# A decoder's last feed-forward stage: rounding to the 4-bit grid in three VectorE passes, and the input tiles quantised in groups of 1, 2, 3 and 2

## The diff under test

The rounding of the normalised values takes three VectorE passes where it took four: one pass on the raw bits makes the (negative) exponent, scaled, and two passes each take a maximum and then add or subtract. The sign of the values is turned in the product ahead of it. The eight input tiles are grouped as 0, 1-2, 3-5 and 6-7. VectorE quantises the first two groups ahead of the second half of the normalisation, the third after hidden(0), the fourth after hidden(1). TensorE's order becomes inputs(0), up(0), inputs(1), up(1), down(0), inputs(2), up(2), down(1), inputs(3), up(3), down(2) and so on, and ScalarE's order follows.

```diff
--- before.py
+++ after.py
@@ -44,6 +44,7 @@
 W_TASKS = 8
 FB = FW // W_TASKS
 X_TILES = 3
+X_FIRST = (0, 1, 3, 6)
 QB = 16
 EPS = 1e-5
 QK_SCALE = HD ** -0.5
@@ -73,7 +74,8 @@
 
 NUDGE = 1.0 - 2.0 ** -24
 HALVES = 1.5 * 2.0 ** 22
-EXPONENT = 0x7F800000
+TWO_OR_FOUR = 0x40800000
+TIMES_HALVES = 22 << 23 | 1 << 22
 
 
 def wait(eng, sem, count):
@@ -280,9 +282,10 @@
         VALUE_TILES = (0, TT, TT + B)
 
         ROWS_LOADED = (16 * 3, 16 * 4, 16 * 4)
-        x_groups = [slice(t * D, min(TT, t + X_TILES) * D) for t in range(0, TT, X_TILES)]
-
-        fp4_tasks = [("x", 0), ("x", 1), ("h", 0), ("x", 2)] + [("h", t) for t in range(1, TT)]
+        x_tiles = [range(t, end) for t, end in zip(X_FIRST, X_FIRST[1:] + (TT,))]
+        x_groups = [slice(r.start * D, r.stop * D) for r in x_tiles]
+
+        fp4_tasks = [("x", 0), ("x", 1), ("h", 0), ("x", 2), ("h", 1), ("x", 3)] + [("h", t) for t in range(2, TT)]
         quantised = lambda *task: W_TASKS + fp4_tasks.index(task) + 1
         V_EARLY = 6
         mark = {}
@@ -736,16 +739,16 @@
 
             def inputs(g):
                 pe.wait_ge(quant_ready, quantised("x", g))
-                for t in range(g * X_TILES, min(TT, (g + 1) * X_TILES)):
+                for t in x_tiles[g]:
                     transpose_tile(lambda c: xq[:, t * D + c * P:t * D + (c + 1) * P])
-                mark["inputs"] = ar.n
+                mark["inputs", g] = ar.n
 
 
             mark["silu"], mark["glu"], mark["hq_used"] = [], [], []
 
             def up(t):
-                if t % X_TILES == 0:
-                    pe.wait_ge(act_free, mark["inputs"])
+                if t in X_FIRST:
+                    pe.wait_ge(act_free, mark["inputs", X_FIRST.index(t)])
                 mark["silu"].append(ar.n + 1)
                 mark["glu"].append(dr.n + 2)
                 for n in range(2):
@@ -769,12 +772,13 @@
                 to_dve(emit)
 
             inputs(0)
-            for t in range(TT):
+            up(0)
+            inputs(1)
+            for t in range(1, TT):
                 up(t)
-                if t < 2:
+                down(t - 1)
+                if t < 3:
                     inputs(t + 1)
-                if t:
-                    down(t - 1)
             down(TT - 1)
 
 
@@ -1171,19 +1175,18 @@
                 sync()
                 step(dve.reciprocal(inverse, scale))
                 sync()
-                step(dve.scalar_tensor_tensor(blocks(dst[:, 0:n]), blocks(src), NUDGE, over_blocks(inverse),
+                step(dve.scalar_tensor_tensor(blocks(dst[:, 0:n]), blocks(src), -NUDGE, over_blocks(inverse),
                                               ALU.mult, ALU.mult))
 
             def quant_round(xn, big, signal=dve_step):
 
                 sync()
-                step(dve.tensor_scalar(big.bitcast(U32), xn.bitcast(U32), EXPONENT, None, ALU.bitwise_and))
+                step(dve.tensor_scalar(big.bitcast(U32), xn.bitcast(U32), TWO_OR_FOUR, TIMES_HALVES,
+                                       ALU.bitwise_and, ALU.bitwise_or))
                 sync()
-                step(dve.tensor_scalar(big, big, 1.0, HALVES, ALU.max, ALU.mult))
+                step(dve.scalar_tensor_tensor(xn, big, HALVES, xn, ALU.max, ALU.add))
                 sync()
-                step(dve.tensor_tensor(xn, xn, big, ALU.add))
-                sync()
-                dve.tensor_tensor(xn, xn, big, ALU.subtract).then_inc(signal, 1)
+                dve.scalar_tensor_tensor(xn, big, HALVES, xn, ALU.max, ALU.subtract).then_inc(signal, 1)
                 steps.n += signal is dve_step
 
             def quant_finish(dst, n):
@@ -1293,12 +1296,12 @@
                 tasks[0] += 1
 
             def inputs(g):
-                dve.wait_ge(x_ready, 4 * TT + min(TT, (g + 1) * X_TILES))
+                dve.wait_ge(x_ready, 4 * TT + x_tiles[g].stop)
                 quantise(x[:, x_groups[g]])
 
             inputs(0)
+            inputs(1)
             layernorm_end(4, add_bank)
-            inputs(1)
 
             def glu(t):
                 for n in range(2):
@@ -1318,6 +1321,8 @@
                     inputs(2)
                 if t + 1 < TT:
                     hidden(t + 1)
+                if t == 0:
+                    inputs(3)
                 add_bank(t)
             layernorm_start(finish)
             layernorm_end(5, finish, ahead=3)
@@ -1507,12 +1512,13 @@
                     emptied(act.activation(sgate[t % 2][:, n * (FI // 2):(n + 1) * (FI // 2)],
                                            bank()[:, 0:FI // 2], ACT.Silu))
 
-            for t in range(TT):
+            gates(0)
+            inputs(1)
+            for t in range(1, TT):
                 gates(t)
-                if t < 2:
+                wide(hqT.rearrange("p (c n) -> p c n", c=FC))
+                if t < 3:
                     inputs(t + 1)
-                if t:
-                    wide(hqT.rearrange("p (c n) -> p c n", c=FC))
                 if t == TT - 2:
                     roots(5, 0)
             wide(hqT.rearrange("p (c n) -> p c n", c=FC))
```

## What the kernel has to compute

```python
def fp4_quant_dequant(x):                      # BLOCK = 16, along the last dim
    xb = x.reshape(shape[:-1] + (shape[-1] // BLOCK, BLOCK))
    scale = jnp.max(jnp.abs(xb), axis=-1, keepdims=True) / 6.0
    scale = jnp.maximum(scale, jnp.float32(1e-12))
    xn = xb / scale
    idx = jnp.searchsorted(_MID, jnp.abs(xn))  # midpoints of 0 .5 1 1.5 2 3 4 6
    q = _GRID[idx] * jnp.sign(xn) * scale
    return q.reshape(shape)

def _L1_ffn_ref(x, w_gate, w_up, w_down):      # 256 -> 704 -> 256
    gate = fp4_linear(x, w_gate)               # both operands quantised
    y = fp4_linear(x, w_up)
    h = jax.nn.silu(gate) * y
    return fp4_linear(h, w_down)
...
x = _layernorm(x + _L1_ffn_ref(x, ...), axis=-1)
```

## Baseline

| | |
|---|---|
| median of 3 runs | 1065.94 us (1065.51 to 1069.66) |
| the profiled execution's own time | 1066.52 us |
| its span | 1064.7 us, mean granted clock 0.896 |
| TensorE matmul busy | 897.7 us, 84% |
| VectorE busy | 703.7 us, 66% |
| ScalarE busy | 432.9 us, 41% |
| GpSimd busy | 138.9 us, 13% |
| 474 to 540 us (weights quantised between the experts' blocks) | TensorE busy in all of it, clock 1.00 |
| last part of the decoder | about 953 us to the end |

### Profiler output for the unedited kernel

The page is one execution under the profiler, slowest core; times in us unless marked ns, Lnnn a source line. Parts: engine busy times, 40 slices in busy tenths (PEclk is TensorE's granted clock), DMA queues, the critical chain, the costliest instruction groups (busy, mean ns, idle before and its releaser), DMA issues. The chain is left out here.

```text
span 1064.7 us, 12023 instructions
## 1 busy us (share of the span) xinstructions
PE 897.7 (84%) x4054; PEld 407.6 (38%) x4054; DVE 703.7 (66%) x1154; ACT 432.9 (41%) x832; POOL 138.9 (13%) x170
## 2 busy tenths in 40 slices
PE   6988898999999879799999524999686799965995
PEld 2565552222222245366667400222232122233663
DVE  4677787788888254136732695887466788659675
ACT  0200411588888933122221311777512177742122
POOL 2200230000000012300000750000123000012111
PEclk9986996799999988899999855999788599998898
DMA  8770268000023373211110265011121001110001
GB/s 279 203 239 10 48 156 161 8 3 8 23 73 110 98 283 139 74 40 50 41 49 30 80 145 176 9 26 26 55 76 49 9 10 25 25 35 1 1 1 40
DMA packets 73718, 77.52 MB, mean 73 GB/s; under 512 B 23239, under 2 KB 59529, under 8 KB 73001
## 3 DMA queue, kind: packets, MB, share of 16 engines
q1 hardware_dynamic: 71868, 72.45, 23.7%
q0 software_dynamic: 1792, 4.33, 1.3%
HBM read 40.08 MB, written 10.17 MB: 47 GB/s over the span
## 5 line engine op out<-in xcount | busy, mean ns | idle before, releaser
L1008 DVE TENSOR_REDUCE negmax<-row_banks 128x1 f32<-128x1024 f32 (+1 forms) x256 | 301.2, 1217 | 74.7 <-PE row_banks L530 74.7
L530 PE MATMUL row_banks<-arena 100*128 100x512 bf16 (+1 forms) x512 | 211.6, 434 | 47.6 <-DMA arena<-parts 24.2
L542 PE MATMUL act_bank<-arena 99*128 99x512 bf16 x512 | 193.5, 392 | 18.8 <-DMA arena<-max_scr 12.9
L530 PEld LDWEIGHTS row_banks<-arena 100*128 100x128 bf16 (+1 forms) x512 | 48.0, 102 | 219.1 <-DVE negmax L1008 155.4
L316 PE MATMUL row_banks<-arena,parts 128*128 (+1 forms) x324 | 92.3, 425 | 0.5 <-ACT parts L1362 0.5
L1407 ACT ACTIVATE pool<-act_bank,maskbias 128x512 f32<-128x512 f32 x128 | 81.3, 687 | 15.4 <-PE act_bank L542 15.0
L542 PEld LDWEIGHTS act_bank<-arena 99*128 99x128 bf16 x512 | 49.1, 99 | 100.2 <-ACT pool L1407 29.5
L1407 ACT ACTIVATE xT<-act_bank,maskbias 128x512 f32<-128x512 f32 x128 | 80.7, 690 | 10.7 <-PE act_bank L542 10.2
L1407 ACT ACTIVATE pool<-act_bank 128x512 f32<-128x512 f32 x128 | 70.3, 598 | 27.5 <-PE act_bank L542 27.2
L1407 ACT ACTIVATE xT<-act_bank 128x512 f32<-128x512 f32 x128 | 70.2, 606 | 17.7 <-PE act_bank L542 17.6
L553 PE MATMUL out_bank<-pool,arena 128*32 128x512 f32 x512 | 70.2, 621 | 0.4
(11 more groups left out here) (218 smaller groups left out, 1218.9 us busy)
## 6 DMA issues: line engine op xcount, KB each, us to landing
arena<-parts SPq DMA_DIRECT2D x144, 128.0 KB, 2.4
arena<-in_w SPq DMA_DIRECT2D x26, 512.0 KB, 6.2
arena<-parts SPq DMA_DIRECT2D x24, 256.0 KB, 7.7
arena<-wmat SPq DMA_DIRECT2D x28, 128.0 KB
xs_scr<-in_zeros SPq DMA_DIRECT2D x1, 2944.0 KB, 12.6
parts<-xs_scr SPq DMA_DIRECT2D x23, 128.0 KB, 2.1
ys_scr<-pool SPq DMA_DIRECT2D x23, 128.0 KB, 1.7
arena<-in_table SPq DMA_DIRECT2D x4, 512.0 KB, 7.5
```

The source lines that it names most:

```text
L530: last = pe.matmul(row_double[double % 2][:, half * 512:(half + 1) * 512], qstack[0:row_rows, u * T + t * P:u * T + (t + 1) * P], kstack[0 ...
L542: pe.matmul(act_bank[n % NS][:, :], kstack[0:KROWS - 1, keys_at(u, k * P, P)], qstack[0:KROWS - 1, u * T:(u + 1) * T], start=True, stop=Tr ...
L1008: dve.tensor_reduce(negmax[:, d * columns:(d + 1) * columns], row_double[n % 2].rearrange("p (c n) -> p c n", c=columns), X_AXIS, ALU.max, ...
```

## On the chip

Change in run time: -0.55%.

The changed kernel took 1061.73 us, median of 11 runs (1058.77 to 1064.38), against 1066.65 us for the kernel before (1065.51 to 1071.11, 11 runs). The ratio is 0.9945, 95% interval 0.993 to 0.996, so 0.55% or 5.9 us less. The profiled execution took 1060.86 us, its span is 1059.1 us, mean granted clock 0.898. The two medians lie 4.9 us apart. One of those, at 2190.08 us, was a slow run and is in no ratio.

A forecast was written before the change was run, and what follows sets the result against it. TensorE was taken to set the last part's pace from about 984 us on, with its earlier waits and the chain behind its last tile on the path. -7.5 + 1.3 - 0.5 = -6.7 us gave 1059.3 us, between 1056.3 and 1064.0.

The forecast's parts named there:

- The main step: Last part, TensorE: with down(0) ahead of inputs(2), up(2) starts near 985.2 instead of 992.70 us, 7.5 us earlier.
- the wait costs twice: TensorE before down(0): 5.82 us idle, then clock 0.62, where its twelve matmuls take 5.73 us against 3.05 for down(1).
- The start of down(0) and of up(2): TensorE, last part: down(0) starts near 978.0 us and up(2) near 985.2, with inputs(2) between them taking about 2.
- What inputs(3) gives back: TensorE, last part: the transposes of inputs(3) now come later and give back 1.3 us.
- The chain behind the last tile: End of the last part: the chain is shorter by the one saved pass, -0.5 us.
- The weights' quantisation: Where weights are quantised: passes are saved, but TensorE is busy throughout, so no gain.
- what the passes are worth: VectorE: the extra pass that goes is 0.53 us per hidden tile; 0.5 us counted behind the last tile.
- a bit pass of 0.89 us: VectorE: a two-operation bit pass costing 0.89 us instead of 0.53 would alone only take the 0.5 us back.

## Looking back

### Why the prediction was right, and which steps were not

The forecast was 1059.3 us with a sum of -6.7 us; the kernel took 1061.73 us, by the ratio 5.9 us less than before (4.9 by the medians), and in the trace the last part, from VectorE's first block maximum of the inputs to its last normalised tile, is 6.8 us shorter (109.0 to 102.2 us). The main step held. That the total came out so close is in part luck, since the passes brought more and the new groups cost more than it counted, and the two nearly cancel. In what follows inputs(g) is the transposes of input group g on TensorE, up(t) the gate and up products of tile t, hidden(t) VectorE's work on its hidden tile, down(t) its transposes and down product.

**Main cause.** TensorE takes the down product of tile 0 ahead of the transposes of the next input group. Before, the hidden tile 0 was ready at 979.0 us, but TensorE stood idle for 5.82 us until 983.72, as the input group came first in its order; then the product took 5.73 us. With this order alone, and neither the passes nor the groups, the last part took 102.5 us, which is 6.55 of the 6.8 us, and the kernel 1060.97 us (ratio 0.9924, 0.9897 to 0.9951, 4 runs). The passes and groups that the title names are not needed for it.

**Two halves of that cause.** The forecast said that the wait costs twice, as idle time and as a low clock behind it. That held. From 980 to 990 us the granted clock was 0.62 (0.51 over the product itself), where it is 1.00 now, and the product took 3.05 us instead of 5.73. Filling the wait with 5.4 us of unneeded matmuls, in the old order, made the part 3.4 us shorter (105.6 us) and the kernel 0.25% (0.9952 to 0.9998). So about half of the gain is the clock, and the rest is the idle time. With the order alone up(2) starts 8.0 us earlier: 3.4 are the clock, and 4.6 are about the 4.7 us for which the finished tile had lain. About 1.0 us of it returns where down(1) now waits for its own hidden tile, and 0.4 at the end. The Trainium skill, "TensorE: Matmul & The Clock Gate", section "What's actually happening", describes the clock gate as throttled by default and released by activity, with 1.2 and 2.4 GHz as its states; the trace agrees (granted clock 0.51 and 1.00, with 5.73 and 3.05 us for the same twelve matmuls).

**The start of down(0) and of up(2).** Forecast 24.95 us into the part for the first and 32.15 for the second (978.0 and 985.2 less 953.05); measured 25.21 and 32.06. Inside that, inputs(2) came 0.7 us later than forecast and its transposes took 1.2 us, not 2; the two errors cancelled. Of the 0.98 us for which TensorE waits for that group, 0.4 is a small VectorE pass that took 0.61 us instead of 0.19 while GpSimd worked (last section).

**What inputs(3) gives back.** Forecast 1.3 us. Between up(2) and up(4) the gain fell from 7.6 to 6.1 us, so 1.5: 1.0 for the transposes and 0.5 where down(2) now waits for its hidden tile. The term was right in size, but half explained.

**The chain behind the last tile.** Forecast -0.5 us. From the start of up(4) to the end the changed kernel took 49.89 us instead of 50.54: 0.65 less. TensorE's wait for the last hidden tile fell from 3.17 to 2.61 us, so 0.56 is the pass; the rest is the last product, which happened to run 0.08 us faster.

**The weights' quantisation.** Forecast nothing. The experts' blocks follow each other at 5.82 us in both traces, 127.09 us for the same 22 of them, with TensorE busy throughout: right.

**The step that failed: what the passes are worth.** The forecast counted the saved pass at the first hidden tile and behind the last one, 0.5 us each, and said that a bit pass of 0.89 us would only take 0.5 back. But with the new groups VectorE is full (9.6 of 10 us from 980 us on) and has four input groups, with their passes, ahead of hidden(2), so that each pass moves TensorE's start. With the fourth pass put back in the changed kernel, the part took 105.7 us: 3.4 more, of which 1.3 are a clock that fell ahead of up(2). In the old kernel, the passes alone took 3.1 us off the part in the trace and 0.24% (2.5 us) off the kernel, not the 1.5 that I expected; 0.6 of it is the pass of the very first input group, which the normalisation waits behind, and 1.0 a clock that rose sooner under up(0) in that trace, which the passes were not shown to cause.

**What the forecast did not ask: what the groups are for.** It priced the new groups as part of one sum. With the order and the passes kept but the groups of 3, 3 and 2 put back, the kernel took 1058.75 us (ratio 0.9919, 0.9899 to 0.994, against 0.9945, 0.993 to 0.996, for the change), and up(4) started 2.8 us earlier in the part. The intervals touch, so for the whole kernel the loss is likely, and in the traces it is seen step by step. In that form six of the eight tiles are transposed before up(1), and two are left for the stretch in which TensorE is full; with the new groups it is five, in two turns, and the first of them waits 0.98 us for VectorE. The passes and the small groups thus nearly cancel: the order alone gives 102.5 us, the order with the passes 100.6, the order with the groups 105.7, all three together 102.2. How the groups do without the new order was not run. Counted to the start of up(4), ahead of the uncertain end, it is 51.5, 49.5, 55.4 and 52.4.

**Why the kernel gained a little less than the part.** The profiled run after entered the part 1.1 us later, and this offset is there by 137 us, before any changed instruction. Over eight traces that entry varies from 951.2 to 956.8 us. That accounts for the difference of the two spans (5.6 us) from 6.8; whether it also explains the ratio was not tested.

### What to carry to other kernels

Where an in-order engine waits, look at what already lies ready behind the wait: here a finished tile lay for 4.7 us, and swapping two calls gave nearly the whole gain of a change with three parts. Price a wait of TensorE twice, once for the idle time and once for the work behind it at the low clock. Run the parts of a change one by one, since two of them can cancel: in the traces shorter passes paid for smaller groups that were not needed.

### What the runs showed of the hardware

- The low clock does not cost the same each time. The last down product, always behind a similar chain of waits, took 4.44 to 4.74 us in six of the eight traces and 5.37 and 5.78 in the other two, against 3.05 at full clock, so a single trace of such a stage is uncertain by about a microsecond. The Trainium skill, "TensorE: Matmul & The Clock Gate", section "What's actually happening", says that the number of slow matmuls at a start varies from run to run of the same kernel. The eight traces are of eight kernels and only fit that; nearer to it, 24 runs of the kernel before took 1065.2 to 1074.4 us, and the five above 1071 us had a mean granted clock of 0.887 to 0.892, the others 0.894 to 0.899.
- The clock was also lost behind short waits: in the kernel with the new groups and four passes, waits of 1.70 and 1.57 us with down(0) between them were followed by a granted clock of 0.55 (984.7 to 988.5 us) and a first quarter of up(2) of 2.42 us instead of 1.45. In the changed kernel, with waits of 1.14 and 0.98 us there, the clock stayed at 1.00.
- A tiny VectorE pass took 0.87 us instead of 0.19 while GpSimd was at work. In the timeline of the kernel after:

```profile
978.76 0.61 DVE L1174 TENSOR_SCALAR qscale<-qscale 128x48 f32<-128x48 f32 x1
...
989.33 1.39 POOL L1685 TENSOR_TENSOR arena<-arena,qscale 128x704 f32<-128x704 f32 x1 [4.32 <-DVE arena L1189]
...
989.88 0.87 DVE L1174 TENSOR_SCALAR qscale<-qscale 128x32 f32<-128x32 f32 x1
```

The last one ended at 990.75, just behind GpSimd's 990.72, and the first at 979.37, behind GpSimd's 979.34 (977.95 + 1.39). In the kernel before, one such pass ended at 979.04 and GpSimd at 979.00. The others in the last part took 0.18 to 0.25 us. The Trainium skill, "SBUF — State Buffer", section "Who interferes with whom", says that a VectorE instruction in a two-port mode and GpSimd exclude each other and that the later one blocks until the other ends; these rows agree, if the small pass ran in such a mode, which no row here shows. It cost VectorE 0.7 us at one input group in the kernels with three groups, and 0.4 and 0.7 us at two in the kernels with four, so it is part of what the new groups cost.
- A product of two f32 operands ran as two matmul instructions: nine calls showed as 18, each 0.30 us at full clock (5.49 us in all). The transposes showed as one each (four for the two tiles of the last input group).
